# PixArt-style transformer block on one core: row-sum scaling, layernorm affine and the copy of V move to ACT, the split of V moves to POOL

## The chip, the cores and the metric

The kernel runs on one core of a Trainium2 chip. The metric is the device time of one launch in microseconds (us). A core has five engines that run their own instruction queues in order: PE (TensorE, matrix products), DVE (VectorE), ACT (ScalarE), POOL (GpSimd) and SP (SyncE, which here only issues DMAs). They wait for one another through semaphores.

## The reference

16 samples of 256 tokens with 256 features go through self attention, cross attention to a context of 256 tokens with 192 features, and a feed-forward layer. Cut to what matters:

```python
attn_in = adaln(x, cond, ln1...)            # layernorm, then * (1 + gain(cond)) + shift(cond)
x = attn(attn_in, attn_in, sa...) + x
cross_in = adaln(x, cond, ln1...)
ctx_n = ln(context) * ca_lnc_w + ca_lnc_b
x = attn(cross_in, ctx_n, ca...) + x
ffn_in = adaln(x, cond, ln2...)
x = gelu(ffn_in @ ff_w1 + ff_b1) @ ff_w2 + ff_b2 + x

def attn(xq, ctx, wq, wkv, wo, bo):         # 16 heads of 64
    q = rope(heads(xq @ wq)); k, v = heads(ctx @ wkv); k = rope(k)
    a = softmax(q @ k.T * 64 ** -0.5)
    return (a @ v) @ wo + bo
```

## The kernel before

**Tiling.** Samples are worked on two at a time, 8 iterations of a loop body. A body has four passes (self and cross attention of two samples, at different stages), a pass has 8 pairs of heads, so a body has 32 steps of one pair (`STEPS`), and 256 pairs run in all. Most products use values split into two float16 parts, high and low, so that three float16 products stand for one float32 product.

**One pair.** For pair g: PE makes the scores of two heads in two PSUM banks (`ps_scores`, 2 buffers; L1193); DVE takes the negated row maxima of all of it (`neg_max`, L800); ACT makes four exponentials of 128x256 in place, with the row sums read out behind each (L927); DVE scales the four row sums by 1/1024 (`row_sum`, L806) and takes the reciprocal (`row_inv`, L809); ACT writes the high part of the probabilities, four operations (L937); DVE writes the low part, four operations (L817), which frees the scores' buffer for pair g+2; SP issues a DMA transpose (`turned_space`, L503); PE multiplies with V into `ps_o` (L1213).

**Work between the pairs.** PE makes projections, transposes of layernorm results, output projections and feed-forward products into three PSUM banks that are used in turn (`bank0` to `bank2`, `BANK_USES`). A bank is filled again only when its last user has emptied it (`emptied_for`). Two of these uses matter here:

- Layernorm (64 of them: `ln`, `ctx`, `ff`): DVE makes the statistics (L704, L709, L712), POOL the power -1/2 (`rstd`, L610) and the normalized rows (`x_hat`, L584), PE transposes them into a bank (L1079), DVE applies gain and shift from the bank into the one buffer `y_T` (L728, two operations), ACT writes the high float16 part (L955, L959), POOL the low part (L593; for `ctx` DVE does, L739).
- V (four chunks of 128x512 in each pass, 128 in all): PE fills a bank, ACT writes the high part from it (L946), DVE the low part from the bank and the high part (L786), and only then is the bank free.

The rotary embedding of a unit of Q or K runs as: DVE makes two products from the bank (L753), SP swaps rows of one with two DMAs (L534, L535, once the sum two units earlier is made, L532), POOL adds (L625). Other users of DVE are `o_parts` (L794), the residual sums (L776); of ACT `o_parts` (L981) and the GELU (L971), for which its function table is loaded, and loaded back for the next exponentials.

**Order.** Each engine's queue is the one list `SCHEDULE`, sorted by moments: each kind of operation has a lag in steps, and each engine runs the items of its kinds in that order. The fraction of a moment is its place within a step. Thus in each step: score 0, V's high part 0.08 after its bank, recip 0.02, high part of the probabilities 0.03, max 0.2, low part 0.31, turn 0.5, exp 0.64.

```python
PAIR_TIME = {"step": 0, "max": 0.2, "exp": 0.64, "recip": 1.02, "probs high": 1.03, "probs low": 1.31, "turn": 1.5,
             "pv": 3.08}
NORM_TIME = {"stats": 0.5, "pow": 0.5, "norm": 0.6, "lnT": 2.49, "affine": 2.56, "bias": 2.01, "ln high": 3.48,
             "ln low": 3.57}
```

`stand_in` moves a semaphore on where an iteration does not exist; it computes nothing.

## Time and profile before

| what | value |
|---|---|
| median of 3 runs | 1759.25 us (1753.46 to 1764.6) |
| profiled execution | 1762.04 us, its span 1758.8 us |
| busy share: PE, DVE, ACT, POOL | 84%, 87%, 68%, 36% |
| mean granted TensorE clock | 0.961 |
| length of a body of 32 steps, from one reciprocal to that of 32 pairs later, 604 to 1207 us | 201 us |

The span runs from the first to the last instruction of the profiled execution; the 3.2 us around it belong to the launch. Busy times of PE are modelled, since its products overlap. A duration of a row on DVE or ACT is longer than the time until the next can start, since neighbours on an engine overlap by some 0.08 us.

### The profile page before, as it was taken

Reading aid. Unit: us, or ns where it says so; the run is one execution under the profiler, and the core shown is the slowest. Engines: PE = TensorE matmul, PEld = TensorE weight load, DVE = VectorE, ACT = ScalarE, POOL = GpSimd, SP = SyncE. Lnnn points to the kernel's source line nnn. Section 1 sums busy time; section 2 is a strip of 40 time slices with the busy share of each in tenths; the row PEclk is TensorE's granted clock in tenths of the full one; section 3 lists DMA queues with packets and bytes.
Section 4 is the critical chain, followed back from the end, with each engine's and each line's share of the span. In section 5 each row is a group of like instructions: output and inputs, shape, how many; then the busy total and the mean of one; then the engine's idle time right before and its main releaser. Section 6 shows DMA issues by size and latency. Waiting matters only on the chain. (4 is left out here: it accounts for less than half of the span.)

```text
span 1758.8 us, 38646 instructions
## 1 busy us (share of the span) xinstructions
PE 1482.4 (84%) x11874; PEld 1030.7 (59%) x11874; DVE 1526.8 (87%) x3162; ACT 1199.4 (68%) x3607; POOL 635.7 (36%) x551
## 2 busy tenths in 40 slices
PE   1658789989898988989898988989889898998875
PEld 1335556657575655657565665757566565756554
DVE  2587998999989999999999999899989999998651
ACT  1264767777686867768686776868677777878371
POOL 2405244343424433343434424342443334332401
PEclk9869999999999999999999999999999999999877
DMA  6273675656565565655666565656656565565441
GB/s 206 86 166 98 144 141 123 146 131 139 126 145 130 125 128 134 141 128 136 128 143 133 131 140 127 136 133 141 130 129 135 132 140 129 127 151 120 91 86 29
DMA packets 597154, 228.00 MB, mean 130 GB/s; under 512 B 545600, under 2 KB 562896, under 8 KB 596432
## 3 DMA queue, kind: packets, MB, share of 16 engines
q1 hardware_dynamic: 587792, 220.29, 56.6%
q10 hardware_dynamic: 9152, 5.13, 1.1%
q8 instruction: 106, 1.74, 0.4%
q14 instruction: 104, 0.85, 0.2%
HBM read 19.82 MB, written 4.19 MB: 14 GB/s over the span
## 5 line engine op out<-in xcount | busy, mean ns | idle before, releaser
L937 ACT ACTIVATE probs<-ps_scores,row_inv 128x256 f16<-128x256 f32 x1024 | 401.8, 476 | 313.5 <-DVE row_inv L809 310.9
L927 ACT ACTIVATE ps_scores<-ps_scores,neg_max 128x256 f32<-128x256 f32 x1024 | 458.4, 450 | 80.8 <-DVE neg_max L800 79.5
L817 DVE SCALAR_TENSOR_TENSOR probs<-ps_scores,row_inv,probs 128x256 f16<-128x256 f32 x1024 | 422.8, 475 | 30.1 <-ACT probs L937 26.8
L1193 PE MATMUL ps_scores<-k_T,q_T 64*128 64x256 f32 x2048 | 304.8, 417 | 167.9 <-DVE probs L817 154.0
L1193 PEld LDWEIGHTS ps_scores<-k_T,q_T 64*128 64x128 f32 x2048 | 186.2, 193 | 242.3 <-DVE probs L817 158.0
L800 DVE TENSOR_REDUCE neg_max<-ps_scores 128x4 f32<-128x1024 f32 x256 | 311.2, 1216 | 8.9 <-PE ps_scores L1193 8.9
L610 POOL TENSOR_TENSOR rstd<-var_eps,minus_half 128x2 f32<-128x2 f32 x64 | 47.6, 744 | 595.1 <-DVE var_eps L712 595.1
L1213 PE MATMUL ps_o<-turned_space,v 128*64 128x256 f16 x3072 | 232.2, 290 | 13.8 <-DMA turned_space<-probs 6.9
L1213 PEld LDWEIGHTS ps_o<-turned_space,v 128*64 128x64 f16 x3072 | 156.7, 114 | 108.0 <-issue 76.8
L927 ACT ACTIVATION_READ_ACCUMULATOR ps_scores<-ps_scores,neg_max 128x1 f32 x1024 | 212.9, 208 | 0.0
L625 POOL TENSOR_TENSOR q_T<-x_cos,swap 128x512 f32<-128x512 f32 x128 | 162.3, 1268 | 76.9 <-DMA swap<-x_sin 63.4
L625 POOL TENSOR_TENSOR k_T<-x_cos,swap 128x512 f32<-128x512 f32 x128 | 162.5, 1269 | 61.2 <-DMA swap<-x_sin 54.0
L806 DVE TENSOR_SCALAR row_sum<-row_sum 128x4 f32<-128x4 f32 x256 | 97.6, 381 | 38.1 <-ACT ps_scores L927 35.2
L1160 PE MATMUL bank<-w,h_T 128*128 128x256 f32 x512 | 120.4, 389 | 2.4 <-ACT h_T L971 2.1
L946 ACT ACTIVATE v<-bank 128x512 f16<-128x512 f32 x128 | 77.1, 610 | 56.0 <-PE bank L1069 37.4
L593 POOL TENSOR_TENSOR ln_T_low<-y_T,ln_T_high 128x512 f16<-128x512 f32 x32 | 37.1, 1158 | 215.2 <-ACT ln_T_high L955 193.1
L753 DVE TENSOR_TENSOR x_cos<-bank,rope_cos_q 128x512 f32<-128x512 f32 x128 | 88.6, 692 | 22.8 <-PE bank L1069 9.6
L1160 PEld LDWEIGHTS bank<-w,h_T 128*128 128x128 f32 x512 | 96.7, 194 | 18.8 <-issue 3.3
L753 DVE TENSOR_TENSOR x_cos<-bank,rope_cos_k 128x512 f32<-128x512 f32 x128 | 88.5, 692 | 21.0 <-PE bank L1069 7.3
L981 ACT ACTIVATE o_parts<-ps_o 128x512 f16<-128x512 f32 x128 | 78.7, 615 | 35.9 <-PE ps_o L1213 34.2
L1069 PE MATMUL bank<-w_ca_o_high,o_parts 128*128 128x256 f16 x512 | 95.4, 284 | 1.6 <-DVE o_parts L794 1.5
L1069 PE MATMUL bank<-ln_T_high,w_sa_q_high 128*128 128x256 f16 x256 | 71.5, 279 | 22.2 <-DVE v L786 16.9
(122 smaller groups left out, 3194.0 us busy)
## 6 DMA issues: line engine op xcount, KB each, us to landing
swap<-x_sin SPq DMA_DIRECT2D x512, 128.0 KB, 2.1
x_in<-in_x SPq DMA_DIRECT2D x16, 256.0 KB, 2.8
turned_space<-probs SPq DMA_TRANSPOSE x256, 4.4
out<-x_res ACTq DMA_DIRECT2D x16, 256.0 KB, 3.1
c_in<-in_ctx SPq DMA_DIRECT2D x16, 192.0 KB, 2.7
v<-in_L_xcond_sa_wq SPq DMA_DIRECT2D x1, 1024.0 KB, 9.8
h_T<-in_L_xcond_sa_wkv SPq DMA_DIRECT2D x1, 1024.0 KB, 11.3
turned_space<-in_L_xcond_sa_wkv SPq DMA_DIRECT2D x1, 1024.0 KB, 13.4
```

Of the source, the lines that this page charges most:

```text
L625: nc.gpsimd.tensor_tensor(out=qk_T[part][:, 2 * u:2 * u + 2, :].rearrange("p a n -> p (a n)"), in0=x_cos[c % COS_SLOTS][:], in1=swap[c % S ...
L753: last = nc.vector.tensor_tensor(out=dst[:].rearrange("p (a n) -> p a n", a=2), in0=src, in1=table[part][:].unsqueeze(1).broadcast_to([P, ...
L800: nc.vector.tensor_reduce(out=neg_max[:, g % NP, :], in_=ps_scores[g % 2][:].rearrange("p (a m) -> p a m", m=N), axis=AX.X, op=ALU.max, ne ...
L806: nc.vector.tensor_scalar(row_sum[:, g % NP, :], row_sum[:, g % NP, :], 1.0 / P_SCALE, None, ALU.mult).then_inc(sum_scaled, 1)
L817: last = nc.vector.scalar_tensor_tensor(out=probs_16[j][:, 1, a * N:(a + 1) * N], in0=ps_scores[j][:, a * N:(a + 1) * N], scalar=row_inv[: ...
L927: last = nc.scalar.activation(block, block, ACT.Exp, bias=neg_max[:, j, a:a + 1], accum_out=row_sum[:, j, a:a + 1])
L937: last = nc.scalar.activation(probs_16[j][:, 0, a * N:(a + 1) * N], ps_scores[j][:, a * N:(a + 1) * N], ACT.Copy, scale=row_inv[:, j, a:a ...
L981: nc.scalar.activation(o_T[0][:, 2 * q:2 * q + 2, :].rearrange("p a n -> p (a n)"), ps_o[:], ACT.Copy, scale=1.0 / P_SCALE).then_inc(o_hig ...
L1069: mm = nc.tensor.matmul(dst, stationary[a], moving[b], start=first and i == 0, stop=last and i == len(TERMS) - 1)
L1160: last = nc.tensor.matmul(dst[:, tt * D:(tt + 1) * D], h_T[:, m, tt * P:(tt + 1) * P], w_2[:, m, :], start=m == tiles[0], stop=m == tiles[-1])
L1193: last = nc.tensor.matmul(ps_scores[g % 2][:, at:at + N], q[rows, s, tt * P:(tt + 1) * P], k[rows, s, :], start=True, stop=True)
L1213: last = nc.tensor.matmul(ps_o[rows, col:col + N], v[n % 2][:, vi, m, head:head + DH], p_T[pi][:, i, :, m, :], start=m == 0 and j == 0, st ...
```

## The change

Four things are moved, and the moments of all other work are kept.

- The scaling of the row sums goes from DVE to ACT, directly behind the fourth exponential, and waits for it.
- The layernorm affine step goes from DVE to ACT (two operations `Identity` with scale and bias, same moment 2.56). ACT waits there for the low part of the layernorm before, which reads the same `y_T`.
- V's bank is copied whole, in float32, by ACT into a new buffer `v_whole` (two slots; ACT waits until the chunk two before it has been split). The bank is free after that copy.
- POOL writes V's high part (a copy to float16) and its low part (a subtraction) from `v_whole`, at the moments 0.6 and 0.62 after the bank's.

```diff
@@ -72,7 +72,7 @@
              "ln low": 3.57}
-V_TIME = {"v high": 0.08, "v low": 0.4}
+V_TIME = {"v copy": 0.08, "v high": 0.6, "v low": 0.62}
 OUTPUT_TIME = {"residual": 0}
...
@@ -103,8 +103,8 @@
         put(t, "bank", ("v", n, tt, half))
-        put(t + V_TIME["v high"], "v high", (n, tt, half))
-        put(t + V_TIME["v low"], "v low", (n, tt, half))
+        for kind, lag in V_TIME.items():
+            put(t + lag, kind, (n, tt, half))
 
...
@@ -273,6 +273,7 @@
         v = [sb(f"v{i}", [P, 2, TT, MID], F16) for i in range(2)]
+        v_whole = sb("v_whole", [P, 2, CHUNK])
         o_parts = sb("o_parts", [P, 2, PAIRS, N], F16)
...
@@ -431,7 +433,7 @@
             if u[0] == "v":
-                return v_ready, v_no(b, u[1:])
+                return v_copied, v_no(b, u[1:])
             return parts_made, unit_no(b, UNIT_ORDER.index(u[1:]))
...
@@ -585,6 +587,22 @@
 
+            def v_high(b, x):
+
+                n, tt, half = x
+                pool.wait_ge(v_copied, v_no(b, x))
+                pool.sem_inc(pool_passed, 1)
+                nc.gpsimd.tensor_copy(v[n % 2][:, 0, tt, half * CHUNK:(half + 1) * CHUNK],
+                                      v_whole[:, V_ORDER.index(x) % 2, :]).then_inc(v_high_made, 1)
+
+            def v_low(b, x):
+
+                n, tt, half = x
+                high, low = [v[n % 2][:, i, tt, half * CHUNK:(half + 1) * CHUNK] for i in range(2)]
+                pool.wait_ge(v_high_made, v_no(b, x))
+                nc.gpsimd.tensor_tensor(out=low, in0=v_whole[:, V_ORDER.index(x) % 2, :], in1=high,
+                                        op=ALU.subtract).then_inc(v_ready, 1)
+
             def layernorm_low(b, x):
...
@@ -711,24 +739,6 @@
 
-            def layernorm_affine(b, it, x):
-
-                kind, at = x
-                w = BANK_USES.index(("lnT", x))
-                src = bank_of(w)
-                dve.wait_ge(bank_filled, filled(b, w))
-                for k, (_, rows) in enumerate(widths(kind)):
-                    if kind == "ctx":
-                        g, s = vec["ca_lnc_w"][0:rows, k:k + 1], vec["ca_lnc_b"][0:rows, k:k + 1]
-                    else:
-                        which = "2" if kind == "ff" else "1"
-                        slot = at if kind == "ff" else PASSES[at][1]
-                        g = gain[which][:, k, bass.ds(it * SLOTS + slot, 1)]
-                        s = shift[which][:, k, bass.ds(it * SLOTS + slot, 1)]
-                    last = nc.vector.tensor_scalar(y_T[0:rows, k, :], src[0:rows, k * N:(k + 1) * N], g, s,
-                                                   ALU.mult, ALU.add)
-                last.then_inc(y_T_made, 1)
-
             def context_low(b, x):
...
@@ -777,15 +787,6 @@
 
-            def v_low(b, x):
-
-                n, tt, half = x
-                w = BANK_USES.index(("v",) + x)
-                high, low = [v[n % 2][:, i, tt, half * CHUNK:(half + 1) * CHUNK] for i in range(2)]
-                dve.wait_ge(v_high_made, v_no(b, x))
-                nc.vector.scalar_tensor_tensor(out=low, in0=bank_of(w)[:], scalar=1.0 / W_SCALE, in1=high, op0=ALU.mult,
-                                               op1=ALU.subtract).then_inc(v_ready, 1)
-
             def o_low(b, quad):
...
@@ -802,9 +803,6 @@
 
-                dve.wait_ge(probs_made, pair(b, g))
-                nc.vector.tensor_scalar(row_sum[:, g % NP, :], row_sum[:, g % NP, :], 1.0 / P_SCALE, None,
-                                        ALU.mult).then_inc(sum_scaled, 1)
                 dve.wait_ge(sum_scaled, pair(b, g))
...
@@ -927,6 +914,9 @@
                 last.then_inc(probs_made, 1)
+                act.wait_ge(probs_made, pair(b, g))
+                nc.scalar.activation(row_sum[:, j, :], row_sum[:, j, :], ACT.Copy,
+                                     scale=1.0 / P_SCALE).then_inc(sum_scaled, 1)
 
...
@@ -938,13 +928,34 @@
 
-            def v_high(b, x):
-
-                n, tt, half = x
+            def v_copy(b, x):
+
                 w = BANK_USES.index(("v",) + x)
                 act.wait_ge(bank_filled, filled(b, w))
-                nc.scalar.activation(v[n % 2][:, 0, tt, half * CHUNK:(half + 1) * CHUNK], bank_of(w)[:],
-                                     ACT.Copy, scale=1.0 / W_SCALE).then_inc(v_high_made, 1)
+                act.wait_ge(v_ready, v_no(b, x) - 2)
+                nc.scalar.activation(v_whole[:, V_ORDER.index(x) % 2, :], bank_of(w)[:], ACT.Copy,
+                                     scale=1.0 / W_SCALE).then_inc(v_copied, 1)
+
+            def layernorm_affine(b, it, x):
+
+                kind, at = x
+                w = BANK_USES.index(("lnT", x))
+                src = bank_of(w)
+                act.wait_ge(bank_filled, filled(b, w))
+                n = NORMS.index(x)
+                act.wait_ge(*operand_ready(b - (0 if n else 1), NORMS[n - 1]))
+                act.sem_inc(act_passed, 1)
+                for k, (_, rows) in enumerate(widths(kind)):
+                    if kind == "ctx":
+                        g, s = vec["ca_lnc_w"][0:rows, k:k + 1], vec["ca_lnc_b"][0:rows, k:k + 1]
+                    else:
+                        which = "2" if kind == "ff" else "1"
+                        slot = at if kind == "ff" else PASSES[at][1]
+                        g = gain[which][:, k, bass.ds(it * SLOTS + slot, 1)]
+                        s = shift[which][:, k, bass.ds(it * SLOTS + slot, 1)]
+                    last = nc.scalar.activation(y_T[0:rows, k, :], src[0:rows, k * N:(k + 1) * N], ACT.Identity,
+                                                bias=s, scale=g)
+                last.then_inc(y_T_made, 1)
 
```

On **ACT**, the steps in which it makes the GELU, before (`o_parts` and then the table for the exponentials):

```order
L927 ACTIVATE ps_scores1,row_sum<-ps_scores1,neg_max 128x256 x4
L971 ACT_TABLE_LOAD
L971 ACTIVATE h_T<-bank0,ff_b1 128x256 x2
L937 ACTIVATE probs_16_1<-ps_scores1,row_inv 128x256 x4
L981 ACTIVATE o_parts<-ps_o 128x512
L927 ACT_TABLE_LOAD
L927 ACTIVATE ps_scores0,row_sum<-ps_scores0,neg_max 128x256 x4
```

and the same place after the change:

```order
L918 ACTIVATE row_sum<-row_sum 128x4
L978 REGISTER_ALU
L982 ACT_TABLE_LOAD
L982 ACTIVATE h_T<-bank2,ff_b1 128x256 x2
L927 ACTIVATE probs_16_1<-ps_scores1,row_inv 128x256 x4
L992 ACTIVATE o_parts<-ps_o 128x512
L944 REGISTER_ALU
L946 REGISTER_ALU
L956 ACTIVATE y_T<-bank1,vec_ca_lnc_b,vec_ca_lnc_w 128x256
L956 ACTIVATE y_T<-bank1,vec_ca_lnc_b,vec_ca_lnc_w 64x256
L909 REGISTER_ALU
L914 ACT_TABLE_LOAD
```

The affine of the context stands between `o_parts` and the exponentials of the same step; the number of table loads is unchanged.

On **DVE**, the end of a step with two chunks of V, before:

```order
L817 SCALAR_TENSOR_TENSOR probs_16_1<-ps_scores1,row_inv,probs_16_1 128x256 x4
L786 SCALAR_TENSOR_TENSOR v1<-bank0,v1 128x512
L794 SCALAR_TENSOR_TENSOR o_parts<-ps_o,o_parts 128x512
L786 SCALAR_TENSOR_TENSOR v1<-bank1,v1 128x512
L806 TENSOR_SCALAR row_sum<-row_sum 128x4
L809 RECIPROCAL row_inv<-row_sum 128x4
L753 TENSOR_TENSOR x_cos0<-bank2,rope_cos_q 128x512
```

and such a step after the change:

```order
L815 SCALAR_TENSOR_TENSOR probs_16_1<-ps_scores1,row_inv,probs_16_1 128x256 x4
L795 SCALAR_TENSOR_TENSOR o_parts<-ps_o,o_parts 128x512
L807 RECIPROCAL row_inv<-row_sum 128x4
L763 TENSOR_TENSOR x_cos2<-bank0,rope_cos_q 128x512
L763 TENSOR_TENSOR x_sin0<-bank0,rope_sin_q 128x512
```

Between the low part of one pair and the reciprocal of the next, three operations are gone.

On **POOL**, the stretch from a layernorm's power to its low part, in a pass in which V is made, before:

```order
L610 TENSOR_TENSOR rstd1<-var_eps1,minus_half 128x2
L584 TENSOR_SCALAR x_hat<-x_res1,moments1,rstd1 128x256 x2
L625 TENSOR_TENSOR q_T<-x_cos2,swap0 128x512
L641 TENSOR_TENSOR x_res1<-x_res1,bias_cross 128x512
L625 TENSOR_TENSOR k_T<-x_cos3,swap1 128x512
L625 TENSOR_TENSOR q_T<-x_cos0,swap0 128x512
L593 TENSOR_TENSOR ln_T1_low<-y_T,ln_T1_high 128x512
```

and after the change:

```order
L628 TENSOR_TENSOR rstd1<-var_eps1,minus_half 128x2
L586 TENSOR_SCALAR x_hat<-x_res1,moments1,rstd1 128x256 x2
L643 TENSOR_TENSOR q_T<-x_cos2,swap0 128x512
L595 CAST v0<-v_whole 128x512
L603 TENSOR_TENSOR v0<-v_whole,v0 128x512
L669 TENSOR_TENSOR x_res1<-x_res1,bias_cross 128x512
L643 TENSOR_TENSOR k_T<-x_cos3,swap1 128x512
L595 CAST v0<-v_whole 128x512
L603 TENSOR_TENSOR v0<-v_whole,v0 128x512
L595 CAST v0<-v_whole 128x512
L603 TENSOR_TENSOR v0<-v_whole,v0 128x512
L643 TENSOR_TENSOR q_T<-x_cos0,swap0 128x512
```

Six operations now stand between the layernorm and the rotary sums and low part behind it.

## Rows read from the trace of the kernel before

**Rows 1.** The page: the span, and busy times by engine.

```profile
span 1758.8 us, 38646 instructions
PE 1482.4 (84%) x11874; PEld 1030.7 (59%) x11874; DVE 1526.8 (87%) x3162; ACT 1199.4 (68%) x3607; POOL 635.7 (36%) x551
```

**Rows 2.** Busy time by windows, each from one reciprocal to the next (16 steps).

```profile
core 0: us, PE busy (x) PEld busy (x) DVE busy (x) ACT busy (x) POOL busy (x), PEclk, DMA share, GB/s
705.53:710.50 4.97, 4.83 (x36) 3.95 (x35) 4.84 (x11) 3.80 (x13) 3.62 (x4) 1.00 0.32 98
710.50:717.77 7.27, 7.27 (x54) 5.87 (x56) 6.50 (x13) 6.99 (x17) 2.54 (x2) 1.00 0.62 136
...
730.56:736.57 6.01, 5.25 (x41) 3.06 (x40) 5.88 (x10) 3.99 (x13) 5.63 (x6) 1.00 0.24 47
736.57:743.03 6.46, 5.06 (x40) 2.98 (x40) 6.34 (x13) 4.92 (x15) 2.44 (x2) 1.00 0.80 183
743.03:748.00 4.97, 4.71 (x40) 2.78 (x40) 4.84 (x11) 3.81 (x13) 0.00 (x0) 1.00 0.53 130
...
773.00:780.24 7.24, 6.74 (x59) 4.21 (x58) 7.13 (x12) 4.86 (x15) 6.83 (x6) 1.00 0.59 91
780.24:785.52 5.28, 3.41 (x17) 1.74 (x17) 5.15 (x11) 3.50 (x12) 1.27 (x1) 0.88 0.66 151
...
796.04:804.80 8.76, 8.76 (x81) 6.72 (x78) 5.96 (x15) 8.48 (x21) 1.57 (x2) 1.00 0.72 157
sum 99.27, PE 90.06 PEld 63.06 DVE 93.32 ACT 73.96 POOL 39.18; mean PE 5.63 PEld 3.94 DVE 5.83 ACT 4.62 POOL 2.45
```

**Rows 3.** Groups of instructions on DVE by line.

```profile
L806 DVE TENSOR_SCALAR row_sum<-row_sum 128x4 f32<-128x4 f32 x256 | 97.6, 381 | 38.1 <-ACT ps_scores L927 35.2 <-issue 2.5
L786 DVE SCALAR_TENSOR_TENSOR v<-bank,v 128x512 f16<-128x512 f32 x128 | 87.1, 681 | 1.9 <-ACT v L946 1.9
L728 DVE TENSOR_SCALAR y_T<-bank,gain,shift 128x256 f32<-128x256 f32 x96 | 47.4, 535 | 8.2 <-PE bank L1079 8.2
```

**Rows 4.** The line of the row-sum scaling: durations in ns, minimum/median/maximum.

```profile
L806 DVE TENSOR_SCALAR row_sum<-row_sum x256: 156/161/1257, 77.0 to 1713.6; 128x4 f32<-128x4 f32 x128
```

**Rows 5.** Timeline of DVE and POOL at the end of one step (start us, us).

```profile
735.25 1.26 POOL L641 TENSOR_TENSOR x_res<-x_res,bias_cross 128x512 f32<-128x512 f32 x1
...
735.34 1.20 DVE L806 TENSOR_SCALAR row_sum<-row_sum 128x4 f32<-128x4 f32 x1
```

**Rows 6.** Timeline of ACT and DVE in the short step 743.03:748.00.

```profile
745.76 0.45 ACT L927 ACTIVATE ps_scores<-ps_scores,neg_max 128x256 f32<-128x256 f32 x1 [0.87 <-DVE neg_max L800]
...
747.48 0.21 ACT L927 ACTIVATION_READ_ACCUMULATOR ps_scores<-ps_scores,neg_max 128x1 f32 x1
...
747.80 0.16 DVE L806 TENSOR_SCALAR row_sum<-row_sum 128x4 f32<-128x4 f32 x1
748.00 0.18 DVE L809 RECIPROCAL row_inv<-row_sum 128x4 f32<-128x4 f32 x1
```

**Rows 7.** Groups of instructions on ACT by line.

```profile
L937 ACT ACTIVATE probs<-ps_scores,row_inv 128x256 f16<-128x256 f32 x1024 | 401.8, 476 | 313.5 <-DVE row_inv L809 310.9 <-DMA turned_space<-probs 2.4
L955 ACT ACTIVATE ln_T_high<-y_T 128x512 f16<-128x512 f32 x32 | 20.5, 640 | 16.4 <-DVE y_T L728 16.4
L959 ACT ACTIVATE ctx_T_high<-y_T 128x256 f16<-128x256 f32 x16 | 6.9, 431 | 1.7 <-DVE y_T L728 1.7
```

**Rows 8.** Groups of instructions on POOL by line.

```profile
L584 POOL TENSOR_SCALAR x_hat<-x_res,moments,rstd 128x256 f32<-128x256 f32 x64 | 77.9, 1225 | 11.5 <-POOL rstd L610 11.5
L593 POOL TENSOR_TENSOR ln_T_low<-y_T,ln_T_high 128x512 f16<-128x512 f32 x32 | 37.1, 1158 | 215.2 <-ACT ln_T_high L955 193.1 <-POOLq L410 22.1
```

**Rows 9.** Waits in total: us, times, longest us.

```profile
PE ps_scores L1193 <- DVE probs L817: 154.0, 130, 6.2
...
SPq L533 <- POOL q_T L625: 102.1, 49, 3.3
```

More of the change, by code:

```diff
@@ L168, in offset @@
         return {"ln": LN_IT[x[1]], "ctx": 0, "ff": -1}[x[0]]
-    if kind in ("unit", "v", "parts", "rope add", "v high", "v low"):
+    if kind in ("unit", "v", "parts", "rope add", "v copy", "v high", "v low"):
         return MAKE_IT[x[0]]
@@ L332, in block_kernel @@
         swapped = [sem(f"swapped{i}") for i in range(SIN_SLOTS)]
-        v_high_made, v_ready = sem("v_high_made"), sem("v_ready")
+        v_copied, v_high_made, v_ready = sem("v_copied"), sem("v_high_made"), sem("v_ready")
         scores_made, max_made, probs_made, sum_scaled, inv_made = (
@@ L339, in block_kernel @@
         gelu_made = sem("gelu_made")
-        sp_passed, dve_passed, pool_passed = sem("sp_passed"), sem("dve_passed"), sem("pool_passed")
+        sp_passed, dve_passed, pool_passed, act_passed = (
+            sem("sp_passed"), sem("dve_passed"), sem("pool_passed"), sem("act_passed"))
         CREDIT = 96
@@ L344, in block_kernel @@
                     x_hat_made, y_T_made, a_high_made, a_T_ready, ctx_T_ready, biased_made, residual_made, parts_made, roped_made,
-                    *swapped, v_high_made, v_ready, scores_made, max_made, probs_made, sum_scaled, inv_made,
+                    *swapped, v_copied, v_high_made, v_ready, scores_made, max_made, probs_made, sum_scaled, inv_made,
                     probs_high, probs_low, *turned, pv_made, o_high_made, o_T_ready, gelu_made]
@@ L627, in body @@
                                                 op=ALU.add).then_inc(roped_made, 1)
+                    elif kind == "v high":
+                        if there:
+                            v_high(ib, x)
+                        else:
+                            stand_in(pool, v_high_made, v_no(ib, x))
+                    elif kind == "v low":
+                        if there:
+                            v_low(ib, x)
+                        else:
+                            stand_in(pool, v_ready, v_no(ib, x))
                     elif kind == "ln low" and x[0] != "ctx":
@@ L834, in body @@
                         elif kind == "recip" and what == "hole":
-                            stand_in(dve, sum_scaled, pair(b, g))
                             stand_in(dve, inv_made, pair(b, g))
@@ L866, in body @@
                                 split(i)
-                    elif kind == "affine":
-                        if there:
-                            layernorm_affine(ib, it, x)
-                        else:
-                            stand_in(dve, y_T_made, normed(ib, x))
                     elif kind == "ln low" and x[0] == "ctx":
@@ L886, in body @@
                             stand_in(dve, residual_made, residual(ib, x))
-                    elif kind == "v low":
-                        if there:
-                            v_low(ib, x)
-                        else:
-                            stand_in(dve, v_ready, v_no(ib, x))
             body(-1, SCHEDULE)
@@ L939, in split_high @@
                 last.then_inc(probs_high, 1)
[L941 to L943 removed]
+            def v_copy(b, x):
                 w = BANK_USES.index(("v",) + x)
                 act.wait_ge(bank_filled, filled(b, w))
[L946 to L947 removed]
+                act.wait_ge(v_ready, v_no(b, x) - 2)
[12 more added lines that the diff above has]
+                        g, s = vec["ca_lnc_w"][0:rows, k:k + 1], vec["ca_lnc_b"][0:rows, k:k + 1]
+                    else:
+                        which = "2" if kind == "ff" else "1"
[5 more added lines that the diff above has]
+                last.then_inc(y_T_made, 1)
             def layernorm_high(b, x):
@@ L996, in body @@
                             stand_in(act, probs_made, pair(b, g))
+                            stand_in(act, sum_scaled, pair(b, g))
                         elif kind == "probs high" and what == "run":
@@ L1015, in body @@
                             split(x)
-                    elif kind == "v high":
+                    elif kind == "v copy":
                         if there:
-                            v_high(ib, x)
+                            v_copy(ib, x)
                         else:
-                            stand_in(act, v_high_made, v_no(ib, x))
+                            stand_in(act, v_copied, v_no(ib, x))
+                    elif kind == "affine":
+                        if there:
+                            layernorm_affine(ib, it, x)
+                        else:
+                            stand_in(act, y_T_made, normed(ib, x))
                     elif kind == "ln high":
```

## The prediction

> **What bounds the kernel now.** I read the page's busy times first [rows 1]: DVE is busy for 1526.8 us of 1758.8, PE for 1482.4, ACT for 1199.4 and POOL for 635.7. An average doesn't say who sets the pace, so I cut sixteen steps (half a body) at the reciprocals, which DVE runs once a pair [rows 2]. In fourteen of them DVE is busy for all but 0.1 to 0.4 us; the two exceptions (7.27 and 8.76 us) are the GELU steps, in which ACT is. DVE's queue therefore sets most steps. But PE is close: over the sixteen steps it is busy 90.06 of 99.27 us, and in steps such as those of 7.27 and 8.76 us all of the time. The waits agree: PE's longest wait, 154.0 us in total, is for the low part of the probabilities on DVE [rows 9], and ACT waits 310.9 us for DVE's reciprocal [rows 7].
>
> The shortest steps take 4.97 us. In one of them [rows 6] the first exponential starts at 745.76, 2.73 us after the step's reciprocal (743.03), the last accumulator read ends at 747.69, the scaling follows and the next reciprocal at 748.00. This loop, reciprocal, rotary products, maximum, exponentials, reciprocal, is a floor, however empty DVE's queue is behind it.
>
> **What DVE loses.** The scaling of the row sums: 256 operations, 0.20 us each from its start to that of the reciprocal [rows 6]. Its group has a mean of 381 ns [rows 3] while the median is 161 and the maximum 1257 [rows 4]: 256 x 0.220 = 56 us are stalls inside the instruction. One of them starts at 735.34 and lasts 1.20 us, just past the end of a POOL operation (735.25 + 1.26) [rows 5]. So 256 x 0.20 + 56 = 107 us. V's low part: 128 x 681 ns [rows 3], less 0.08 overlap, 128 x 0.60 = 77 us. The affine: 64 pairs of operations, 2 x 535 ns less the overlaps, 0.91 each, 58 us. Together 242 us, 0.95 us of a mean step of 6.28. If DVE were the only bound, the time would be 1762 - 242 = 1520.
>
> The stall is a case of a rule of the Trainium skill ("SBUF — State Buffer", "SBUF: two separate sides"): the port pair that VectorE and GpSimd share is an exclusive lock, and the loser blocks for the whole instruction. The same page of the Trainium skill gives ACT ports of its own. By that rule the 56 us vanish with the move to ACT; the trace agrees in so far as the stall stands in rows 5.
>
> **What stays or comes instead, step by step.** The new floor: accumulator read ends, then ACT's scaling. No row shows a four-column operation on ACT from SBUF. I take it from 640 ns at 512 columns and 431 at 256 [rows 7], which leaves 431 - 209 = 0.22 at none; the bounds are 0.16 (DVE's own [rows 4]) and 0.43. With 0.04 us for each hand-over the floor is 2.73 + 1.93 + 0.30 = 4.95 us, as long as now; at 0.43 it would be 5.15. Short steps gain nothing.
>
> The affine on ACT: two operations of 431 or 476 ns [rows 7], less overlap, with the start, 0.9 us (bounds 0.8 and 1.1). V's copy has the shape of the high part that it replaces, so its price is unchanged.
>
> I go through the sixteen steps with: DVE's end at 4.2 us after the reciprocal plus 0.6 for each output or residual and 1.3 for statistics; the exponentials at 2.7, or when ACT is through with 1.65 (high part), 0.55 for each output, V copy or high part and 0.9 for the affine, whatever is later; the next reciprocal 2.23 behind their start.
> - 6.01 us (730.56): V's low part and a 1.2 us stall go; 4.95. So does a like step of 6.00. Gain 2.1.
> - 6.46 (736.57): V and affine go from DVE; 4.95, gain 1.5. But the affine and a V copy now run on ACT between exponentials and high part, so the next step (4.97) becomes 5.3 by ACT, and about 5.6 since PE, with 5.25 + 5.06 us of work for the two steps ahead (now 9.9 us), brings its scores late. Loss 0.6.
> - 7.24 (773.00): two low parts and a stall go; two copies and an output on ACT put the exponentials at 3.1: 5.35. Gain 1.9.
> - 5.28 (780.24): floor, gain 0.3; the step behind it gets the delayed high part, loss 0.25.
> - 7.27 (710.50), a GELU step: ACT's own queue sets it, and the context's affine is put into that queue. Loss 0.9.
> - 8.76 and the two 4.97 beside: no change.
> - The other six, 37.3 us together by the row of the sum, have statistics, residuals or outputs on DVE that stay. One loses a low part (0.65), one an affine that ACT has room for (0.45, of 0.6), the others the scaling (0.2 each, less where PE binds): 1.5.
>
> Sum: 2.1 + 1.5 - 0.6 + 1.9 + 0.3 - 0.25 - 0.9 + 1.5 = 5.5 us of 99.27. PE's 90.06 us would then fill 96% of 93.8 us, so there is no room for more.
>
> **POOL.** It gets 256 operations. The subtraction has a row of the same shape and types, 1158 ns [rows 8]. The copy from float32 to float16 has none: it reads one operand where the subtraction reads two, so I bound it below by half of that, 0.58, and above by twice the 128x256 operation, 2.45 [rows 8]. I take 1.1, near the operation of equal width. POOL's busy time grows by 128 x 2.26 = 289 to 925 us. The average has room, the queue has pinches: the step of 7.24 us has 6.83 us of POOL's work and the next one 1.27 [rows 2]; with two splits put in (4.5 us) that is 12.6 us of work in what is to be 5.35 + 4.95 us. The splits stand ahead of rotary sums that SP's next swap waits for (SP already waits 102.1 us for q sums [rows 9]), and the transpose of the probabilities is queued behind that swap on SP. A rotary sum late by some 4.5 us makes a transpose late by 2 to 3 us, of which the slack of one step before PE needs it hides all but about 0.7. With two such places in a half, take 1 us off. V itself is needed three steps after its copy, which hides the split.
>
> The Trainium skill speaks against this part ("GPSIMD Engine Reference", "4.1 Engine selection"): elementwise work belongs on VectorE, GpSimd being about twice as slow with two inputs. Here 1158 ns stand against DVE's 681. The Trainium skill (the same page, "3.1 Elementwise — side-by-side cycle accounting") has 769 ns for a one-input loop over 512 elements; by that estimate POOL would get 247 us.
>
> The second half of a body is longer (101.8 us) and holds about 1.2 us more of stalls behind V; I give it 6.1, the first 5.5 - 1 = 4.5. That is 5.3 for each of 16 halves: 16 x 5.3 = 85 us. The first and last halves, part of them holes, may give less, and PE's lost waits for V's low part (the bank is free earlier) a little more. The forecast is 1762 - 85 = 1677 for the profiled execution, 1674 against the median, which is 2.8 lower. Its own range is 1640 (PE alone binding, 7.6 us a half gained) to 1715 (3 us a half).
>
> **Rivals.**
> 1. *ACT takes most of it.* If ACT's wait for its own exponentials drains it, with the scaling at 0.43 us, each step costs 0.2 more (51 us), or the affine 0.3 more in the ACT-bound steps. 1715 to 1742. For it: ACT's chain stands in the loop of every short step. Against: DVE waits for itself with a gap of 0.04 us.
> 2. *PE is the bound already.* In the steps of 7.27 and 8.76 us and in five of those left out of rows 2, PE is busy throughout. If its modelled ends are true and its late work is passed on, the gain is under 1%: 1742 to 1776. Against: 154 us of PE's waits are for DVE.
> 3. *POOL turns late, slower than before.* If the copy costs 2.45 us, POOL gets 1.3 x 8 = 11 us more in each half, its pinches run over (15.3 us of work in 10.3), SP's queue stands, transposes, swaps and the slots of `v_whole` come late, and DVE's rotary products and ACT's copies wait. It decides at 5.5 us of lateness a half, about 0.7 us for each V chunk, that is a copy above 1.8 us. At 2.45 it costs 9 to 10 us a half against 5.5: 1762 + 16 x 4 = 1826 at the end; 1800 in the middle.
> 4. *The stall stays*, moved to another DVE operation: 56 us of 242 come back, in the steps that gained most: 1762 - 85 + 45 = 1722. It falls into the range of rival 1.
>
> **The numbers.** Forecast 0.60, more than forecast (under 1640) 0.05, rivals 1 and 4 together 0.16, rival 2 0.10, rival 3 0.09. Under 1% (17.6 us) this kernel's measurement can hardly tell from no change. Faster: 0.60 + 0.05 + 0.16 = 0.81; same 0.10; slower 0.09. To hold 8 in 10 the range goes from 1635 to 1745: forecast, rivals 1 and 4 and the edge of rival 2.
>
> **What the profile after would show.** Right: short steps still 4.95 us, steps of 6.0 and 7.24 us at about 5 and 5.4, GELU steps at 8.2, DVE busy near 1300 us with no row of 1.2 us among its small operations, PE near 90% busy, POOL near 925. Wrong: short steps at 5.2 (ACT's scaling), POOL's casts above 1.8 us, SP waiting for POOL and PE for `turned_space`, or DVE's products waiting for swaps.

## The result and the profile after

| what | before | after |
|---|---|---|
| median, runs taken side by side | 1757.99 us (4 runs) | 1736.39 us (4 runs, 1731.84 to 1737.34) |
| ratio of the medians | | 0.9869, 95% interval 0.9832 to 0.9906 |
| profiled execution, its span | 1762.04, 1758.8 us | 1731.84, 1729.5 us |
| inner bodies (the six between the first and the last), mean | 201.1 us | 197.2 us |
| first body, last body | 224.9, 204.9 us | 219.2, 207.4 us |

The change gains 1.3% of time, 21.6 us between medians. The forecast was 1674 us, a gain of 85 us; the time lies within the stated range of 1635 to 1745 us, but 62 us above the forecast, so only a quarter of the gain came.

The page after, against [rows 1]:

```profile
span 1729.5 us, 39170 instructions
PE 1475.5 (85%) x11874; PEld 1032.3 (60%) x11874; DVE 1310.3 (76%) x2650; ACT 1303.5 (75%) x3991; POOL 854.6 (49%) x807
```

DVE lost 216.5 us of busy time and the span 29.3. No engine became busier than DVE had been: the rest went into waits. The same half body after, in windows from one reciprocal to the next, with the columns of [rows 2]. They answer to the steps there in their order, except that the one of 5.28 us (4.93 after) is left out, that 747.98 is a step which [rows 2] leaves out, and that the last row is its like a half body later:

```profile
690.20:695.13 4.93, 4.60 (x36) 3.75 (x34) 4.76 (x10) 3.73 (x14) 3.59 (x4) 1.00 0.31 96
695.13:703.58 8.45, 8.45 (x64) 6.65 (x66) 5.55 (x10) 8.35 (x20) 2.54 (x2) 1.00 0.66 141
...
715.78:720.64 4.86, 3.64 (x34) 2.43 (x34) 4.16 (x9) 4.20 (x14) 4.31 (x4) 1.00 0.47 81
720.64:726.56 5.92, 5.92 (x48) 3.45 (x44) 4.76 (x10) 4.68 (x15) 5.76 (x7) 1.00 0.73 118
726.56:731.79 5.23, 4.60 (x40) 2.93 (x40) 4.26 (x9) 5.09 (x17) 3.18 (x4) 1.00 0.76 171
...
747.98:757.51 9.53, 7.56 (x57) 5.23 (x56) 6.11 (x14) 4.12 (x14) 1.37 (x2) 0.82 0.88 194
757.51:763.72 6.21, 6.21 (x52) 3.54 (x52) 4.76 (x10) 5.28 (x16) 5.67 (x6) 1.00 0.04 12
...
779.25:788.29 9.04, 9.04 (x82) 6.98 (x79) 5.80 (x14) 8.94 (x22) 2.64 (x3) 1.00 0.72 155
...
849.94:856.19 6.25, 5.79 (x55) 4.38 (x56) 5.84 (x15) 4.23 (x14) 1.16 (x1) 1.00 0.72 172
```

The step that answers to 747.98 in the kernel before:

```profile
766.68:773.03 6.35, 6.35 (x54) 4.22 (x49) 6.00 (x15) 4.02 (x13) 1.18 (x2) 1.00 0.63 141
```

Three things are to be seen. The steps of 6.01, 6.46 and 7.24 us of [rows 2] now take 4.86, 5.92 and 6.21, and short ones 4.93. The GELU steps, 7.27 and 8.76 before, take 8.45 and 9.04. And one step, which took 6.35 to 7.1 us before (7.8 once), takes 9.53, with no engine busy for more than 7.56 of it and a granted clock of 0.82. The step at 849.94 has nearly the same work, a clock of 1.00, and takes 6.25. Over the six inner bodies the step comes to 9.40 us in the first half of a body (6.46 before) and 8.77 in the second (6.99 before). It takes back 2.9 and 1.8 us of the 4.8 and 3.8 that the other fifteen steps give.

The new operations and the reciprocal, groups by line after (the copy to float16 in the third row has no like in the trace of before):

```profile
L918 ACT ACTIVATE row_sum<-row_sum 128x4 f32<-128x4 f32 x256 | 52.8, 206 | 8.1
L807 DVE RECIPROCAL row_inv<-row_sum 128x4 f32<-128x4 f32 x256 | 45.1, 176 | 168.5 <-ACT row_sum L918 159.2 <-issue 7.4
L595 POOL CAST v<-v_whole 128x512 f16<-128x512 f32 x128 | 78.2, 611 | 64.2 <-ACT v_whole L936 64.2
L603 POOL TENSOR_TENSOR v<-v_whole,v 128x512 f16<-128x512 f32 x128 | 148.1, 1157 | 10.3
```

and the durations of the first of them (ns, minimum/median/maximum), against [rows 4]:

```profile
L918 ACT ACTIVATE row_sum<-row_sum x256: 205/206/208, 74.7 to 1684.7; 128x4 f32<-128x4 f32 x128
```

**What fills the long step.** The timeline of POOL and of SP's queue ahead of it (start us, us):

```profile
737.97 0.71 POOL L628 TENSOR_TENSOR rstd<-var_eps,minus_half 128x2 f32<-128x2 f32 x1 [3.23 <-DVE var_eps L740]
738.64 0.61 POOL L595 CAST v<-v_whole 128x512 f16<-128x512 f32 x1
739.33 1.16 POOL L603 TENSOR_TENSOR v<-v_whole,v 128x512 f16<-128x512 f32 x1
740.47 2.44 POOL L586 TENSOR_SCALAR x_hat<-x_in,moments,rstd 128x256 f32<-128x256 f32 x2
742.87 1.27 POOL L643 TENSOR_TENSOR q_T<-x_cos,swap 128x512 f32<-128x512 f32 x1
...
744.24 0.46 SPq L536 DMA_DIRECT2D swap<-x_sin  x1
744.75 0.59 SPq L537 DMA_DIRECT2D swap<-x_sin  x1
745.59 1.84 SPq L505 DMA_TRANSPOSE turned_space<-probs  x1
```

and the low part of the same pair on DVE with PE behind the transpose:

```profile
741.51 0.48 DVE L815 SCALAR_TENSOR_TENSOR probs<-ps_scores,row_inv,probs 128x256 f16<-128x256 f32 x1
...
750.06 0.84 PE L1230 MATMUL ps_o<-turned_space,v 128*64 128x256 f16 x12 [1.97 <-DMA turned_space<-probs]
...
751.53 0.63 PE L1086 MATMUL bank<-w_ca_o_high,o_parts 128*128 128x256 f16 x2
751.96 0.42 PE L1086 MATMUL bank<-w_ca_o_low,o_parts 128*128 128x256 f16 x1
```

Read it backwards. PE waits 1.97 us for a transpose that SP issues at 745.59, while its source was complete at 741.99 (741.51 + 0.48): 3.6 us late. SP issued nothing in between because a swap of rotary rows stands ahead of the transpose in its queue, and waits for the sum that frees its `swap` slot. That sum ends at 744.14 (742.87 + 1.27), since POOL had the two operations of a V split (1.8 us) between the power and the normalization.

Half of this lateness is old. The same pair before, where the source was complete at 759.06 (757.41 + 1.65):

```profile
757.41 1.65 DVE L817 SCALAR_TENSOR_TENSOR probs<-ps_scores,row_inv,probs 128x256 f16<-128x256 f32 x4
758.27 1.27 POOL L625 TENSOR_TENSOR q_T<-x_cos,swap 128x512 f32<-128x512 f32 x1
759.62 0.47 SPq L534 DMA_DIRECT2D swap<-x_sin  x1
...
760.98 1.83 SPq L503 DMA_TRANSPOSE turned_space<-probs  x1
```

There the same chain made the transpose 1.9 us late, and PE did not wait. The change added 1.7 us, nearly the length of the split, and that went over PE's slack. In total SP now waits 223.6 us for q sums, against 102.1 [rows 9], and PE 34.9 us for `turned_space`, 41 times, against 6.9 us and 4 times. The PE products behind its wait start 0.21 us apart for each, instead of 0.11: PE runs at the lower of its two levels (1.2 of 2.4 GHz) for part of the step.

### The profile page after: what moved, and what is told of

Same layout as the page of the kernel before. It is cut to its first block and busy times, and to the rows that moved or that the text cites. A ratio compares the mean times of both kernels' runs of the same rounds, so it can differ in the third digit from the quotient of the medians.

```text
span 1729.5 us, 39170 instructions
## 1 busy us (share of the span) xinstructions
PE 1475.5 (85%) x11874; PEld 1032.3 (60%) x11874; DVE 1310.3 (76%) x2650; ACT 1303.5 (75%) x3991; POOL 854.6 (49%) x807
## 5 line engine op out<-in xcount | busy, mean ns | idle before, releaser
L1230 PE MATMUL ps_o<-turned_space,v 128*64 128x256 f16 x3072 | 227.8, 286 | 46.9 <-DMA turned_space<-probs 34.9
L914 ACT ACTIVATION_READ_ACCUMULATOR ps_scores<-ps_scores,neg_max 128x1 f32 x1024 | 223.3, 218 | 0.0
L643 POOL TENSOR_TENSOR k_T<-x_cos,swap 128x512 f32<-128x512 f32 x128 | 162.4, 1269 | 49.0 <-DMA swap<-x_sin 45.6
L807 DVE RECIPROCAL row_inv<-row_sum 128x4 f32<-128x4 f32 x256 | 45.1, 176 | 168.5 <-ACT row_sum L918 159.2
L603 POOL TENSOR_TENSOR v<-v_whole,v 128x512 f16<-128x512 f32 x128 | 148.1, 1157 | 10.3
L936 ACT ACTIVATE v_whole<-bank 128x512 f32<-128x512 f32 x128 | 77.4, 604 | 53.2 <-PE bank L1086 31.5
L595 POOL CAST v<-v_whole 128x512 f16<-128x512 f32 x128 | 78.2, 611 | 64.2 <-ACT v_whole L936 64.2
L1086 PE MATMUL bank<-w_ca_o_high,o_parts 128*128 128x256 f16 x512 | 107.4, 307 | 1.6 <-DVE o_parts L795 1.5
```

Of the source, the lines that this page charges most:

```text
L603: nc.gpsimd.tensor_tensor(out=low, in0=v_whole[:, V_ORDER.index(x) % 2, :], in1=high, op=ALU.subtract).then_inc(v_ready, 1)
L643: nc.gpsimd.tensor_tensor(out=qk_T[part][:, 2 * u:2 * u + 2, :].rearrange("p a n -> p (a n)"), in0=x_cos[c % COS_SLOTS][:], in1=swap[c % S ...
L914: last = nc.scalar.activation(block, block, ACT.Exp, bias=neg_max[:, j, a:a + 1], accum_out=row_sum[:, j, a:a + 1])
L1086: mm = nc.tensor.matmul(dst, stationary[a], moving[b], start=first and i == 0, stop=last and i == len(TERMS) - 1)
L1230: last = nc.tensor.matmul(ps_o[rows, col:col + N], v[n % 2][:, vi, m, head:head + DH], p_T[pi][:, i, :, m, :], start=m == 0 and j == 0, st ...
```

## The experiments

Each kernel was timed in several rounds beside the kernel before on the same chip; ratios are to that kernel's median, with 95% intervals. Two questions led: does the late transpose explain what is missing, and what is each of the moved parts worth?

**V's split undone.** The change with V's high part on ACT and the low part on DVE, at their old moments:

```diff
-V_TIME = {"v copy": 0.08, "v high": 0.6, "v low": 0.62}
+V_TIME = {"v high": 0.08, "v low": 0.4}
...
-                return v_copied, v_no(b, u[1:])
+                return v_ready, v_no(b, u[1:])
...
+                nc.vector.scalar_tensor_tensor(out=low, in0=bank_of(w)[:], scalar=1.0 / W_SCALE, in1=high, op0=ALU.mult,
+                                               op1=ALU.subtract).then_inc(v_ready, 1)
```

> The changed kernel with the V part undone (high part by ACT and low part by DVE straight from the bank, POOL as before); the row-sum scaling and the affine stay on ACT. Theory A (POOL's splits delay a rotary sum, SP stands at the swap and the transposes behind it come late): DVE gets 128 x 0.6 us of low parts back, of which about 2 us a half body on steps that it bounds, but the 9.4 us step near the pass boundary falls to about 6.3: about 96 us a half body, 1690 to 1710 us. Theory B (PE's own work is the bound already): no better than the changed kernel, 1730 to 1745.

Measured: 1694.83 us, ratio 0.9645 [0.9624, 0.9665]. The long step takes 6.36 us in the first half of a body: its transpose is 2.2 us late, and PE waits 0.55 us. With only two of the parts moved the kernel is 42 us faster than with all three: V's part, as it stands in the change, is a loss beside the other two.

**The split 0.1 of a step earlier**, which puts it ahead of the power on POOL; the work on each engine is the same:

```diff
-V_TIME = {"v copy": 0.08, "v high": 0.6, "v low": 0.62}
+V_TIME = {"v copy": 0.08, "v high": 0.5, "v low": 0.52}
```

> The changed kernel with the V split's moments 0.50 and 0.52 after its bank in place of 0.60 and 0.62, so that the fourth chunk of the self passes' V stands ahead of the layernorm's power on POOL and not between power and normalization; work and buffers are the same. Theory A: the rotary sum behind the normalization comes 1.8 us earlier, the 9.4 us step falls to 7 or less, 2 to 4 us a half body: 1675 to 1710 us. Theory B: nothing changes, 1730 to 1740.

Measured: 1695.05 us, 0.9642 [0.9625, 0.9658], the long step 6.43 us in the first half, its transpose 2.2 us late. So the loss lies not in POOL's amount of work, but in its place in the queue.

**Four swap slots instead of two**, so that a swap doesn't wait for the sum two units back (the same constant gives the swaps' source `x_sin` four slots as well); and, as its control, the same in the kernel before:

```diff
-        COS_SLOTS, SIN_SLOTS = 4, 2
+        COS_SLOTS, SIN_SLOTS = 4, 4
```

> The changed kernel with four slots instead of two for x_sin and swap, so that SP's swap waits for the rotary sum four units back and not two; nothing else. Theory A: SP no longer stands, its waits for q and k sums (291 us in total in the changed kernel) fall below 50 us, the transposes go out when the low part is there, and the time is 1665 to 1690 us, as forecast. Theory B: SP's waits fall as well, but the time stays at 1725 to 1740.

> Control: the kernel before with four slots for x_sin and swap. Theory A: SP's waits for sums (156 us) fall, but DVE's queue sets the steps, so 1745 to 1758 us. If it gains more than 20 us, the swap's wait had cost the kernel before too and the comparison with the changed kernel has to take that off.

Measured: the change with four slots 1690.33 us, 0.9616 [0.9589, 0.9644]; the kernel before with them 1756.88 us, 0.9996 [0.9982, 1.0011]. The first is 0.3 us above the range expected of the late transpose, far below the 1725 of the other theory. The same step and SP's waits in the change with four slots:

```profile
727.88:734.11 6.23, 6.23 (x58) 4.56 (x57) 5.93 (x15) 4.22 (x14) 1.16 (x1) 1.00 0.65 147
...
SPq L502 <- DVE probs L815: 367.2, 253, 8.8
SPq L533 <- DVE x_sin L763: 208.7, 150, 10.8
SPq L548 <- POOL x_hat L586: 38.7, 14, 2.9
```

SP now waits for no rotary sum; its transposes wait for their own source (in this step they are issued 0.2 us behind it), and the step takes 6.23 us with PE busy throughout and its clock at 1.00. Here POOL keeps its late split, and only the link from POOL to SP is cut. So the late transpose is shown as the cause, and V late for its own sake is excluded. In the kernel before, SP waits for no rotary sum either with four slots, and the time stays the same: the 1.9 us of lateness there cost nothing that the runs can tell.

**Parts alone.** For kernels in which other parts are recombined, the transpose of the probabilities was replaced by a plain DMA of the same 512 KB, from the same queue and buffers, that reverses sixteen blocks of 128 columns instead of transposing. What these kernels multiply with V is therefore not the reference's probabilities. The edit, in all kernels from here on:

```diff
-                sp.dma_start_transpose(probs_T[j].rearrange("p i a n -> p (i a) n"),
-                                       probs_16[j][:].rearrange("p i n -> p (i n)")).then_inc(turned[j], 16)
+                src = probs_16[j][:].rearrange("p i n -> p (i n)").rearrange("p (a n) -> p a n", n=P)
+                sp.dma_start(probs_T[j].rearrange("p i a n -> p (i a) n"), src[:, ::-1, :]).then_inc(turned[j], 16)
```

Both stand-ins first, of the kernel before and of the change:

> Base of the next runs: the kernel before, with the transposing DMA of the probabilities replaced by a plain DMA of the same bytes that writes the 16 blocks of 128 columns in reverse order (256-byte pieces). The transpose of the probabilities is left out, so the attention's values are not the reference's; every instruction of the engines stays. DVE's queue sets the steps, and a transfer isn't on it: 1740 to 1760 us.

> The changed kernel with the same plain DMA (the transpose of the probabilities left out). Theory A (a late rotary sum makes SP late with the transfer): the copy should land sooner than the transpose's 4.3 us, which shortens the lateness but not SP's standing, so a part of the 3.3 us a half body stays: 1700 to 1730 us, and SP's waits for q and k sums stay near 290 us. If the transpose itself were the cause, 1690 or less.

Measured: 1755.40 us, 0.9979 [0.9955, 1.0002], and 1728.58 us, 0.9834 [0.9789, 0.9878]. The plain DMA lands in 4.2 us (transpose: 4.3), the first half of an inner body takes 99.4 us against 99.9, and the change gains 27 us (22 with the transpose). They can stand for the two kernels; what follows is compared with the 1755.4 of the first.

The scaling alone (V and affine as before), and V alone (scaling and affine on DVE):

> The kernel before with only the row-sum scaling moved to ACT, with the plain DMA (the transpose of the probabilities left out). Theory C (the long scalings are waits for a POOL operation and end with the move): three steps a half body lose 1.0 to 1.2 us each and nine others 0.2, 4.9 us a half, 60 to 78 us below its base, and no small DVE operation shows a maximum above 0.3 us. Theory D (the wait passes to the next DVE operation): only the 0.2 are gained, 25 to 32 us below its base, and another row's maximum rises to 1.2 us.

> The kernel before with only V moved (ACT copies the bank, POOL splits, moments 0.60 and 0.62), scaling and affine on DVE, with the plain DMA (the transpose of the probabilities left out). Theory C: POOL's 256 more operations meet the scaling more often, so its mean rises from 381 ns to 450 or more and eats up much of the 77 us of low parts; with theory A's lateness on top the time is within 20 us of its base. Without C and A it would be about 40 us below its base.

Measured: scaling alone 1684.27 us, 0.9572 [0.9529, 0.9615]; V alone 1720.40 us, 0.9787 [0.9736, 0.9838]. That is 71 and 35 us; the scaling alone gives more than the whole change. The reciprocal, which is now DVE's only four-column operation on the row sums, in the kernel with the scaling alone (ns, minimum/median/maximum; answers to [rows 4]):

```profile
L806 DVE RECIPROCAL row_inv<-row_sum x256: 158/176/180, 73.5 to 1638.5; 128x4 f32<-128x4 f32 x128
```

No stall of 1.2 us is left, and none moved to the reciprocal. With V alone moved the stalls were expected to grow with POOL's work. They did not, and the gain of 35 us is above the 20 that were expected at most; the scaling's group there (against [rows 3]):

```profile
L825 DVE TENSOR_SCALAR row_sum<-row_sum 128x4 f32<-128x4 f32 x256 | 80.4, 314 | 75.1 <-ACT ps_scores L941 73.3 <-issue 1.6
```

Its mean fell from 381 to 314 ns, and DVE waits 73.3 us ahead of it for the exponentials instead of 35.2. So DVE is there first more often, and the operation starts at another moment of POOL's work; that this is why it stalls less is not shown. Here too the long step is longer (7.0 and 7.9 us in the two halves), with the transpose 3.3 to 3.4 us late: V's part makes the lateness without the other two.

The change with both cures (V's split earlier and four swap slots), and that kernel with its affines on DVE again:

> The changed kernel with both cures (V split at 0.50 and 0.52, four slots for x_sin and swap), with the plain DMA (the transpose of the probabilities left out). If the cures take away the same lateness, which theory A says, they don't add: 1678 to 1690 us, against 1690 and 1695 for one of them each. If there were two losses: 1645 to 1655.

> As the cured kernel, with all affines back on DVE, with the plain DMA (the transpose of the probabilities left out). The affine's move costs 1.2 us in each GELU step that it stands in (8.45 against 7.27) and gains 0.3 to 0.6 in three others, of which PE takes a part; undone: 0.4 to 0.9 us a half body less, 1665 to 1680 us, the fastest so far. If the affine's move were a gain once POOL is cured: 1695 or more.

Measured: 1687.53 us, 0.9595 [0.9558, 0.9633], and 1666.74 us, 0.9482 [0.9441, 0.9523]. The cures don't add, as they should not if they cure the same wait. The affines on DVE gain another 21 us: their move is a loss. What is left in the fastest kernel is the scaling and V's part with both cures; it is 17.5 us below the scaling alone (1684.27, timed at another time), so V's part seems a gain of that size once its place in the queues is right. The page of the last one:

```profile
span 1662.8 us, 39012 instructions
PE 1463.1 (88%) x11874; PEld 1028.1 (62%) x11874; DVE 1358.1 (82%) x2778; ACT 1247.0 (75%) x3863; POOL 853.3 (51%) x807
```

The change with its affines on DVE but without cures, and the cured kernel with only the context's affine on DVE:

> The changed kernel with all affines back on DVE and no cure, with the plain DMA (the transpose of the probabilities left out). Scaling alone gives 1684, V alone 1720, all three 1729. Theory A needs only V's splits and short steps, not the affine: the 9.2 us step stays above 8, 1705 to 1725 us. If the affine on ACT made the lateness: 1670 to 1685.

> As the cured kernel, with only the context's affine back on DVE, with the plain DMA (the transpose of the probabilities left out). If ACT's queue alone sets the step of 8.45 us, it returns to 7.6, 0.8 us a half body: 12 to 14 us below the cured kernel. If PE's work there sets it, under 5 us below.

Measured: 1700.82 us, 0.9689 [0.9646, 0.9732], and 1679.00 us, 0.9552 [0.9519, 0.9586]. Both miss what was expected: the first lies between the two ranges, with the long step at 7.7 and 8.0 us in the two halves instead of above 8, and the second, 8.5 us below the cured kernel, between the 12 to 14 of the one theory and the under 5 of the other. The GELU step falls from 8.45 to 7.58 us, which would be 16 x 0.87 = 14 us; the other 5 are given back elsewhere. The kernel without affines on ACT and without cures shows the long step in both forms:

```profile
635.82:643.39 7.57, 5.96 (x55) 4.47 (x56) 5.90 (x16) 4.12 (x14) 1.16 (x1) 1.00 0.69 204
...
1018.60:1027.78 9.18, 7.57 (x55) 5.32 (x56) 5.90 (x15) 4.12 (x14) 1.16 (x1) 0.81 0.68 196
```

PE waits 1.84 us for its transpose in both. Over the six inner bodies the step takes 7.7 us in first halves and 8.0 in second, against 9.2 and 9.3 in the like kernel with the affines on ACT. The lateness is not what differs: the transpose is 3.6 us late in both kernels, and PE waits 1.8 us in nearly all of these steps. At a clock of 1.00 the step of the first half takes 7.3 us here and 7.7 there. Most of the difference goes with the granted clock: it was below 1.00 in nine of the twelve long steps with the affines on ACT and in four of twelve with them on DVE. Why the level falls more often there wasn't tried.

## Why the prediction was wrong

**The step that failed: POOL's lateness.** The prediction named the chain (splits ahead of rotary sums, SP's swap behind the sum, the transpose behind the swap) and said that the slack of one step "hides all but about 0.7". The sum takes 1 us off for it, and in so many words from the first half of a body only (5.5 - 1); how the second half's 6.1 was reached isn't worked out. Measured in the long step, with four swap slots for comparison, it costs 9.40 - 6.23 = 3.2 us in the first half of a body and 8.77 - 6.19 = 2.6 in the second, and 1.3 a body in the steps around: the six inner bodies gain 3.9 us each in the change and 10.9 with four slots, where 10.6 was the forecast (2 x 5.3). So it costs 7.0 us a body, 3.5 a half, and 4 us in the first body (which gains 5.7, and 9.8 with four slots).

Two things made it larger than the sum had it. First, the slack was counted as if it were unused. The lateness that the splits added, 1.7 us, was less than the 2 to 3 forecast, but it came on top of 1.9 us that the kernel before already had there. PE waits about 1.6 us less than the transpose is late (3.6 and 1.97 us in the change, 2.2 and 0.55 with V's split undone), so in the shorter steps of the change all that is added to the 1.9 is waited for. ACT and DVE wait behind PE (ACT's high part 2.02 us for the transpose, DVE's residual 2.12 us for PE). Second, behind its wait PE ran at the lower level for part of the step, which the sum had nothing for. One long step of the change has the same wait of 1.97 us and a clock of 1.00:

```profile
1341.50:1349.38 7.88, 5.91 (x57) 4.37 (x56) 6.12 (x14) 4.12 (x14) 1.37 (x2) 1.00 0.88 199
```

It takes 7.88 us against 9.53 at a clock of 0.82. Read from these rows, the wait costs 7.88 - 6.23 = 1.65 us and the lower level 9.53 - 7.88 = 1.65 more. PE waiting for `turned_space` was named among the signs of being wrong. The mechanism was rival 3's and its place was right; its size was 3.5 times the 1 us of the sum, and short of rival 3's turning point at 5.5 us a half.

**The second miss: the last body.** "The first and last halves may give less", I wrote, and gave each 5.3 us. The last body became 2.5 us longer. In it one stretch between two reciprocals is without attention, before and after (windows as above):

```profile
1639.16:1677.04 37.88, 35.10 (x251) 24.08 (x252) 20.69 (x39) 12.79 (x28) 16.72 (x14) 0.95 0.30 84
```

```profile
1606.71:1651.06 44.35, 36.56 (x251) 24.55 (x252) 17.12 (x31) 14.19 (x31) 23.41 (x22) 0.88 0.26 72
```

It takes 6.5 us more, and POOL is busy for 6.7 us more; the granted clock is 0.88 instead of 0.95. After, POOL's queue in it:

```profile
1626.94 1.27 POOL L643 TENSOR_TENSOR k_T<-x_cos,swap 128x512 f32<-128x512 f32 x1
1628.17 0.60 POOL L595 CAST v<-v_whole 128x512 f16<-128x512 f32 x1
1628.85 1.16 POOL L603 TENSOR_TENSOR v<-v_whole,v 128x512 f16<-128x512 f32 x1
...
1640.22 1.16 POOL L603 TENSOR_TENSOR v<-v_whole,v 128x512 f16<-128x512 f32 x1
1641.33 1.27 POOL L643 TENSOR_TENSOR k_T<-x_cos,swap 128x512 f32<-128x512 f32 x1
1643.02 1.27 POOL L643 TENSOR_TENSOR q_T<-x_cos,swap 128x512 f32<-128x512 f32 x1 [0.43 <-DMA swap<-x_sin]
```

From 1626.94 to 1642.60 no operation of POOL waits, and four splits of 1.76 us stand among them, with no steps to hide them. The runs put the loss on V's part: the stretch takes 37.74 us with V's split undone and 38.36 with the scaling alone, but 46.34 with V alone. It still takes 45.6 with four swap slots, so late swaps aren't the cause. How much of it is POOL's work and how much the lower clock isn't separated. Against the forecast of 10.6 the last body is 13 us short.

The account: six inner bodies are 6.7 us each short of the forecast (40), the first body 4.9, the last 13.1, and the stretches outside the bodies give 2.8 that weren't forecast: 55 us. The profiled execution was forecast at 1677 and took 1731.8.

**What held, by the prediction's own steps.**
- The stalls: 56 us were to vanish with the scaling, and the scaling alone gave 71 (107 us of DVE's time). ACT's scaling takes 205 to 208 ns all 256 times (row above), and on DVE no operation of a few columns stalls but one of 0.88 us (`var_eps`). With the lock between VectorE and GpSimd of the Trainium skill ("SBUF — State Buffer", "SBUF: two separate sides"), from which ACT is free, the trace agrees.
- ACT's scaling was taken at 0.22 us and has 0.206; short steps 4.86 to 4.93 against 4.95. The cast was taken at 1.1 us and has 0.61, near the lower bound (0.58); POOL is at 854.6 instead of 925, DVE at 1310.3 instead of near 1300.
- The steps of 6.01 us: 4.86 (forecast 4.95). The step behind the one of 6.46: 5.26 (5.6).
- Mis-sized steps: 6.46 came to 5.9 instead of 4.95 (PE, busy for all 5.92 us, brings `ps_o` late to ACT), 7.24 to 6.2 instead of 5.35 (PE busy throughout here too: rival 2 in these two). With four slots this step takes 5.8 and 5.5 us in the two halves, so about half of its miss is the late transpose again. The GELU steps lost 1.18 instead of 0.9 and 0.3 instead of nothing: the scaling is in ACT's queue there as well, which I had counted in short steps only. That is 2.4 us a half in the change and about 2 with four slots, made up in part by the other six steps, which gained 2.6 us together instead of 1.5 (with four slots, first half).
- The sum of the steps came near for all that: without the late transpose an inner body gains 10.9 us, where 5.5 + 6.1 = 11.6 stood before the 1 us was taken off. Part of this is luck, since misses of 2 us a half and gains that weren't forecast balance in it.

**Rivals.** Rival 1 (ACT) holds for the affine: undoing it gains 21 us in the cured kernel. The scaling alone is 71 us below its base (with the plain DMA), scaling and affine (V's split undone, with the transpose) 63 below its own. I had balanced the affine's 58 us on DVE against 0.9 us of ACT's time in one step, and saw that it goes into a GELU step; but most of the DVE time that it frees lay, as I read it, under PE or ACT by then; no run shows that. Rival 4 (the stall stays) is excluded by the reciprocal's maximum of 180 ns.

**Open.** The parts don't add up (71 and 35 us alone, 55 together without cures); how much of that is the long step and how much PE, which is at 88% in the fastest kernel, isn't separated. Nor is it settled when the level falls: of the twelve long steps in the inner bodies ten take 9.25 us or more, at a clock of 0.82 or less, and one takes 7.88 at 1.00 with the same wait. In the twelfth, of 6.25 us, PE waits only 1.05 us; there the level had fallen two steps earlier (0.82 in the step at 838.06), and that step and the next took 5.26 and 6.62 us instead of 4.87 and 5.62. The fastest form, 1666.7 us, was run with the plain DMA only; with the transpose the best measured is the change with four swap slots, 1690.3.

## What to carry to other kernels

Before work is put into an engine's in-order queue, follow not only that engine's slack but the queue behind it, and ask how much of the slack there is already used: here two operations of 1.8 us together made a DMA 3.6 us late instead of 1.9, and that DMA had nothing to do with them. Time the smallest part of a change alone: one tiny operation taken from DVE was worth more than everything together. And look for the stretches of fill and drain, in which nothing hides work that costs nothing in the steady state.

## What was unexpected of the hardware

**A wait of PE can cost twice.** In eleven of the twelve long steps of the change PE waits 1.96 to 2.31 us for the transpose. In ten of them the granted clock is 0.82 (0.68 in one, of 10.52 us) and the step takes 9.25 us or more; the eleventh has 1.00 and takes 7.88. The wait isn't all that decides. In the kernel before PE waits 2.2 us for the low part of the probabilities one step before eleven of the like steps, and the level is low in only four of these steps. PE is busy throughout the step then, and the lower level alone costs 0.6 to 0.7 us:

```profile
866.86:873.93 7.07, 7.07 (x55) 4.84 (x52) 6.09 (x15) 4.02 (x13) 1.18 (x2) 0.81 0.68 148
...
967.77:974.12 6.35, 6.35 (x55) 4.23 (x49) 6.00 (x15) 4.02 (x13) 1.18 (x2) 1.00 0.63 141
```

The output projection's products show it over the whole span, in the change and in the change with four swap slots (mean ns 307 and 278; 284 before):

```profile
L1086 PE MATMUL bank<-w_ca_o_high,o_parts 128*128 128x256 f16 x512 | 107.4, 307 | 1.6 <-DVE o_parts L795 1.5
```

```profile
L1086 PE MATMUL bank<-w_ca_o_high,o_parts 128*128 128x256 f16 x512 | 92.3, 278 | 1.6 <-DVE o_parts L795 1.5
```

The Trainium skill ("TensorE: Matmul & The Clock Gate", "HAM oscillation — how this bites in real kernels") tells of waits for DMAs behind which products run at half speed; the trace agrees in kind. No run sets the clock by itself, so how the 3.2 us divide into wait and clock (1.65 each by the rows above) is read from rows, not shown by an experiment.
